# Decoder layer with a state-space scan on eight cores: the head reordered, products of step 1 and six more C products on GpSimd, a tanh one step later

### What is the reference?

```python
# x: (128, 64, 128); inner width 256, 16 states, 4 taps, 64 columns for dt
proj = x @ W_in
raw, gate = jnp.split(proj, 2, axis=-1)
conv = jax.lax.conv_general_dilated(raw, conv_w, ..., feature_group_count=INTER)   # causal, 4 taps
h = jax.nn.silu(conv + conv_b)
ssm_p = h @ W_x
ts, Bmat, C = jnp.split(ssm_p, [DTR, DTR + DST], axis=-1)
dt = jax.nn.softplus(ts @ W_dt + b_dt)
A = -jnp.exp(A_log)
dA = jnp.exp(dt[..., None] * A)
dBu = dt[..., None] * Bmat[:, :, None, :] * h[..., None]
y = _ssm(dA, dBu, C)          # state = dA * state + dBu; y = sum over states of state * C
y = (y + h * D) * jax.nn.silu(gate)
x = _layernorm(x + y @ W_out)
x = _layernorm(x + _xattn(x, ctx_1024, mask, ...))
x = _layernorm(x + jnp.tanh(x @ weight @ aux_weight1 @ aux_weight2 + bias))
```

### Which lines change?

- `x` stays the first load of the SyncE queue; `W_in` moves from ScalarE's queue to SyncE's, behind it, and `A_log` and the small conv vectors move to ScalarE's queue.
- A: ScalarE takes the exponential of `A_log` before it is spread; TensorE spreads it with 4 matmuls of 32 columns, not 16 of 16, and ahead of `raw`; the sign is put into `sel4`, and the passes over `a_rep` for exponential and sign are gone. VectorE's work on A stands ahead of the taps.
- The warming matmuls ahead of `raw0` are two, not one.
- Step 1's products of h and B: ScalarE copies the two spread h from PSUM into `dbu`, GpSimd multiplies them by B; VectorE did both from PSUM. The `WORK` banks follow.
- `tanh_conv(1, 0)` and `(1, 1)` stand behind steps 4 and 5 on ScalarE, not 3 and 4.
- C products of steps 6, 9, 12, 15, 21 and 30 go from VectorE to GpSimd.

```diff
...
     EARLY = 2
-    POOL_C = (3, 17, 19, 22, 23, 25, 27, 29)
+    POOL_C = (3, 6, 9, 12, 15, 17, 19, 21, 22, 23, 25, 27, 29, 30)
 
...
     WORK = {
-        HEAD: [("xtr", 0, 7), ("vec", 0, 6), ("raw0", 0, 4), ("raw1", 0, 5), ("xtr", 1, 7), ("arep", 0, 6), ("gate0", 0, 2),
-               ("gate1", 0, 3), ("gate0", 1, 0), ("gate1", 1, 1), ("ssp", 0, 6), ("hrep0", 0, 7),
-               ("dt0", 0, 5), ("brep", 0, 2), ("hrep1", 0, 4), ("hrep2", 0, 3), ("hrep3", 0, 6), ("dtrep0", 0, 2), ("dtrep1", 0, 7),
-               ("dtrep2", 0, 4), ("dtrep3", 0, 5)],
+        HEAD: [("xtr", 0, 7), ("vec", 0, 6), ("arep", 0, 3), ("raw0", 0, 4), ("raw1", 0, 5), ("xtr", 1, 7), ("gate0", 0, 2),
+               ("gate1", 0, 3), ("gate0", 1, 0), ("gate1", 1, 1), ("ssp", 0, 6), ("hrep0", 0, 7), ("dt0", 0, 4),
+               ("brep", 0, 5), ("hrep1", 0, 3), ("hrep2", 0, 6), ("dtrep0", 0, 2), ("dtrep1", 0, 7), ("hrep3", 0, 4),
+               ("dtrep2", 0, 5), ("dtrep3", 0, 3)],
         0: [("dt1", 0, 6)],
...
 
-    KEEP_WARM = {("raw0", 0): ("raw0", 0, 1), ("sc1", 0): ("pt0", 0, 3), ("pv0", 0): ("pv0", 0, 3), ("pv1", 0): ("pv1", 0, 3), ("pv2", 0): ("pv2", 0, 3),
+    KEEP_WARM = {("raw0", 0): ("raw0", 0, 2), ("sc1", 0): ("pt0", 0, 3), ("pv0", 0): ("pv0", 0, 3), ("pv1", 0): ("pv1", 0, 3), ("pv2", 0): ("pv2", 0, 3),
                  ("pt6", 0): ("pt6", 0, 3), ("pv3", 0): ("pv3", 0, 4), ("x2trb", 1): ("x2trb", 1, 2)}
...
                 sp.dma_start(x_in[:, 0, :, :], x_rows[0]).then_inc(x_loaded[0], 16)
-                sp.dma_start(vec_rows[0:KC, :], t["L0_attn_conv_w"].rearrange("k o c -> (k o) c")).then_inc(vec_in, 16)
-                sp.dma_start(vec_rows[KC:KC + 1, :], row(t["L0_attn_conv_b"], 1)).then_inc(vec_in, 16)
+                sp.dma_start(w_in[:, 0:CH], t["L0_attn_W_in"][:, 0:CH]).then_inc(raw_in, 16)
                 sp.dma_start(x_in[:, 1, :, :], x_rows[1]).then_inc(x_loaded[1], 16)
-                sp.dma_start(a_log[:, :, :], t["L0_attn_A_log"].rearrange("(c p) n -> p c n", p=P)).then_inc(a_in, 16)
+                sp.dma_start(w_in[:, CH:2 * CH], t["L0_attn_W_in"][:, CH:2 * CH]).then_inc(gate_in, 16)
                 for dst, src in ((w_x[:, :, :], t["L0_attn_W_x"].rearrange("(c p) n -> p c n", p=P)),
...
                 if kind == "arep":
-                    pe.wait_ge(a_in, 16)
+                    pe.wait_ge(act_const, 1)
                     pe.wait_ge(dve_const, DVE_SPREAD)
-                    for i in range(NG):
-                        last = mm(bank[:, i * NS:(i + 1) * NS], spread[:, i % (NG // NH2), :], a_log[:, i // (NG // NH2), :],
-                                  start=True, stop=True, skip_group_check=True)
+                    for i in range(NG // NH2):
+                        last = mm(bank[:, i * NH2 * NS:(i + 1) * NH2 * NS], spread[:, i, :],
+                                  a_log[:, :, :].rearrange("p c n -> p (c n)"), start=True, stop=True, skip_group_check=True)
                     last.then_inc(work_ready, 1)
...
 
+                if s == 0:
+                    copy("hrep3", 0, dbu[:, 1, R:2 * R])
                 if s == 1:
                     softplus(0, 1, 0)
                     softplus(0, 1, 1)
                 if s == 2:
                     softplus(0, 1, 2)
                     nc.scalar.preload_act_table_set("exp_and_others")
-                if s in (3, 4):
-                    tanh_conv(1, s - 3)
+                if s in (4, 5):
+                    tanh_conv(1, s - 4)
                 if s == 7:
...
 
-            act.dma_start(w_in[:, 0:CH], t["L0_attn_W_in"][:, 0:CH]).then_inc(raw_in, 16)
-            act.dma_start(w_in[:, CH:2 * CH], t["L0_attn_W_in"][:, CH:2 * CH]).then_inc(gate_in, 16)
+            act.dma_start(a_log[:, :, :], t["L0_attn_A_log"].rearrange("(c p) n -> p c n", p=P)).then_inc(a_in, 16)
+            act.dma_start(vec_rows[0:KC, :], t["L0_attn_conv_w"].rearrange("k o c -> (k o) c")).then_inc(vec_in, 16)
+            act.dma_start(vec_rows[KC:KC + 1, :], t["L0_attn_conv_b"].rearrange("(o n) -> o n", o=1)).then_inc(vec_in, 16)
+            nc.scalar.preload_act_table_set("exp_and_others")
+            act.wait_ge(a_in, 16)
+            A(a_log[:, :, :], a_log[:, :, :], ACT.Exp).then_inc(act_const, 1)
+            copy("xtr", 0, xTp[:, 0, :, KC - 1:])
             nc.scalar.preload_act_table_set("silu_and_others")
-            copy("xtr", 0, xTp[:, 0, :, KC - 1:])
             act.wait_ge(dve_const, DVE_VEC)
...
             nc.scalar.preload_act_table_set("natural_log_exp_and_others")
-            act.wait_ge(dve_const, DVE_A)
-            A(a_rep[:, :, :], a_rep[:, :, :], ACT.Exp).then_inc(act_const, 1)
             for turn in range(3):
                 softplus(0, 0, turn)
-            act.wait_ge(dve_const, DVE_NEG_A)
+            copy("hrep2", 0, dbu[:, 1, 0:R])
+            act.wait_ge(dve_const, DVE_ZERO)
 
...
 
-                dve.wait_ge(softplus_step[c], (g + 1) * 3)
+                dve.wait_ge(softplus_step[c], g * 3 + 3)
                 read_out(V.scalar_tensor_tensor(dt[:, c, :], held(f"dt{c}", g), 0.0, dt[:, c, :], ALU.max, ALU.add),
...
 
-            def early_inputs(s):
-
-                for c in range(2):
-                    read_out(V.tensor_tensor(dbu[:, s, c * R:(c + 1) * R], held(f"hrep{2 * s + c}", 0), b_rep[:, 0, :],
-                                             ALU.mult), f"hrep{2 * s + c}", 0)
+            def early_inputs(c):
+
+                read_out(V.tensor_tensor(dbu[:, 0, c * R:(c + 1) * R], held(f"hrep{c}", 0), b_rep[:, 0, :], ALU.mult),
+                         f"hrep{c}", 0)
 
             def early_dbu(s, c):
 
-                released(dve, f"hrep{2 * s + c}", 0)
+                if s == 0:
+                    released(dve, f"hrep{c}", 0)
+                else:
+                    dve.wait_ge(hb_ready, c + 1)
                 dve.wait_ge(exp_ready, 2 * s + c + 1)
...
             const(V.tensor_reduce(ysel[:, :], ident[:, :].rearrange("p (c i) -> p c i", i=N4), AX.X, ALU.add))
-            const(V.tensor_reduce(sel4[:, :], ident[:, :].rearrange("p (c i) -> p i c", i=N4), AX.X, ALU.add))
+            const(V.tensor_reduce(sel4[:, :], ident[:, :].rearrange("p (c i) -> p i c", i=N4), AX.X, ALU.add, negate=True))
             src = held("vec", 0)[:, 0:NH2 * (KC + 1)].rearrange("p (c k) -> p c k", c=NH2)
             read_out(V.tensor_copy(vec[:, :, :], src), "vec", 0)
             dve.wait_ge(bank_read[bank_of("vec", 0)], reads("vec", 0))
             const(V.memset(unused[:, :], 0.0))
             assert count["consts"] == DVE_VEC
-            earlier_taps(0)
-            earlier_taps(1)
             settle()
-            read_out(V.tensor_tensor(a_all[:, :, :].rearrange("p g (q i) -> p (g q) i", i=N4),
-                                     held("arep", 0)[:, 0:NG * NS].rearrange("p (g i) -> p g i", i=N4),
-                                     sel4[:, :].unsqueeze(1).to_broadcast([P, NG * NQ, N4]), ALU.mult), "arep", 0)
+            rows_a = held("arep", 0)[:, 0:NG * NS].rearrange("p (j c n) -> p c j n", j=NG // NH2, c=NH2)
+            for c in range(NH2):
+                last = V.tensor_tensor(a_all[:, c * (NG // NH2):(c + 1) * (NG // NH2), :].rearrange("p j (q i) -> p j q i", i=N4),
+                                       rows_a[:, c].rearrange("p j (q i) -> p j q i", i=N4),
+                                       sel4[:, :].unsqueeze(1).unsqueeze(1).to_broadcast([P, NG // NH2, NQ, N4]), ALU.mult)
+            read_out(last, "arep", 0)
             released(dve, "arep", 0)
             const(V.tensor_reduce(a_rep[:, :, :].rearrange("p g q -> p (g q)"),
                                   a_all[:, :, :].rearrange("p g (q i) -> p (g q) i", i=N4), AX.X, ALU.add))
             assert count["consts"] == DVE_A
+            earlier_taps(0)
+            earlier_taps(1)
             read_out(V.tensor_copy(ssp[0:SSP, 0, :], held("ssp", 0)[0:SSP, :]), "ssp", 0)
             for g, name in ((0, "gate0"), (1, "gate1")):
                 released(dve, name, 1)
                 const(V.memset(da[:, g, :].rearrange("p (b s) -> p b s", b=NB)[:, :, 0:1], 0.0))
-            dve.wait_ge(act_const, 1)
-            const(V.tensor_scalar(a_rep[:, :, :], a_rep[:, :, :], -1.0, None, ALU.mult))
-            assert count["consts"] == DVE_NEG_A
+            assert count["consts"] == DVE_ZERO
             read_out(V.tensor_copy(b_rep[:, 0, :], held("brep", 0)), "brep", 0)
             released(dve, "brep", 0)
             early_inputs(0)
+            early_inputs(1)
             step_sizes(0, 0)
             step_inputs(0, 0)
-            early_inputs(1)
 
...
                                 ).then_inc(rstd_ready[w], 1)
+
+            released(pool, "brep", 0)
+            for c in range(2):
+                released(pool, f"hrep{EARLY + c}", 0)
+                Q.tensor_tensor(dbu[:, 1, c * R:(c + 1) * R], dbu[:, 1, c * R:(c + 1) * R], b_rep[:, 0, :],
+                                ALU.mult).then_inc(hb_ready, 1)
 
...
```

(5 more changed lines are left out.)

### What does the profiler show before the change?

How to read it: one execution, slowest core, us unless ns; L and a number is a source line. 1 busy time by engine, 2 the same in 40 slices (tenths; PEclk the granted TensorE clock), 3 DMA queues, 4 the chain that set the end, 5 groups by cost and what they waited for, 6 DMA issues and landing times.

```text
span 206.4 us, 3322 instructions; the slowest of 8 cores (202.0 to 206.4 us)
## 1 busy us (share of the span) xinstructions
PE 152.2 (74%) x858; PEld 67.4 (33%) x863; DVE 161.5 (78%) x260; ACT 103.7 (50%) x169; POOL 112.2 (54%) x63
## 2 busy tenths in 40 slices
PE   4899999499259419546653988586669989998960
PEld 1463344023011102204322214232341743576630
DVE  5073599993896999999999999999997559854353
ACT  2149334830638873777474657556660136755110
POOL 1199002659984639886749999996740120032111
PEclk9999999956957976988995599999985999999555
DMA  4700279948945007881189600000110000000001
GB/s 107 210 0 0 65 133 219 201 163 152 207 118 140 0 2 154 240 230 25 20 266 210 139 0 0 0 3 10 23 21 2 2 0 3 0 3 27 24 18 38
DMA packets 15588, 16.37 MB, mean 79 GB/s; under 512 B 4809, under 2 KB 9362, under 8 KB 15570
## 3 DMA queue, kind: packets, MB, share of 16 engines
q1 hardware_dynamic: 15282, 15.89, 32.3%
q10 hardware_dynamic: 288, 0.26, 0.7%
HBM read 6.58 MB, written 0.66 MB: 35 GB/s over the span
## 4 chain that ended last, share of the span: by engine, by line
PE 26%; DVE 26%; issue 16%; SPq 13%; DMA 6%; POOL 5%; ACT 5%; DVEq 1%; POOLq 0%; ACTq 0%
DVE st L983 12%; SPq L293 5%; DVE st L991 5%; SPq L300 5%; POOL dbu L1225 4%; DMA u_rep<-u 3%; PE ps L448 3%; DVE nmax L1034 3%; SPq L307 3%; PE ps L441 2%; DMA x_in<-in_x_dram 2%; PE ps L425 2%; PE ps L612 2%; PE ps L601 2%; PE ps L480 2%
## 5 line engine op out<-in xcount | busy, mean ns | idle before, releaser
L1225 POOL TENSOR_TENSOR dbu<-u_rep,b_rep 128x1024 f32<-128x1024 f32 x30 | 70.3, 2361 | 25.9 <-DMA u_rep<-u 16.9
L983 DVE TENSOR_TENSOR_SCAN st<-ps,dbu 128x512 f32<-128x512 f32 x64 | 74.7, 1207 | 7.0 <-ACT ps L705 6.5
L705 ACT ACTIVATE ps<-dt_rep,a_rep 128x504 f32<-128x504 f32 x60 | 40.5, 683 | 23.1 <-DVE st L983 22.8
L655 PE MATMUL ps<-st,ysel 128*32 128x512 f32 x128 | 29.9, 764 | 11.4 <-DVE st L991 11.4
L991 DVE TENSOR_TENSOR st<-st,ps 128x1024 f32<-128x1024 f32 x24 | 28.6, 1195 | 0.0
L1251 POOL TENSOR_TENSOR rstd<-var_eps,minus_half 128x2 f32<-128x2 f32 (+1 forms) x9 | 7.2, 804 | 34.4 <-DVE var_eps L1008 34.4
L1233 POOL TENSOR_TENSOR st<-st,c_rep 128x1024 f32<-128x1024 f32 x8 | 18.9, 2359 | 4.5 <-DVE st L983 4.5
L601 PE MATMUL ps<-ident,pr 128*128 128x128 f32 x64 | 9.3, 280 | 7.2 <-DVE att L1048 5.7
L693 ACT ACTIVATE prT<-ps 128x512 f32<-128x512 f32 x16 | 9.0, 591 | 9.0 <-PE ps L601 8.1
L655 PEld LDWEIGHTS ps<-st,ysel 128*32 128x32 f32 x128 | 4.1, 119 | 29.1 <-issue 29.0
L776 ACT ACTIVATE pr<-pr 128x1024 f32<-128x1024 f32 x8 | 8.5, 1058 | 6.1 <-DVE pr L1039 6.1
(11 more groups left out here) (153 smaller groups left out, 233.6 us busy)
## 6 DMA issues: line engine op xcount, KB each, us to landing
dt_rep<-dt SPq DMA_DIRECT2D x16, 256.0 KB, 4.7
u_rep<-u SPq DMA_DIRECT2D x16, 256.0 KB, 5.1
c_rep<-bc_rows SPq DMA_DIRECT2D x8, 256.0 KB, 4.9
b_rep<-bc_rows SPq DMA_DIRECT2D x7, 256.0 KB, 4.2
x_in<-in_x_dram SPq DMA_DIRECT2D x2, 256.0 KB, 4.8
w_conv<-in_L_attn_conv_w_dram SPq DMA_DIRECT2D x1, 512.0 KB
ctx_in<-in_ctx_dram SPq DMA_DIRECT2D x2, 256.0 KB, 4.7
k_bd<-kT SPq DMA_DIRECT2D x32, 16.0 KB
```

The source lines that it names most:

```text
L655: last = mm(ps[j * C32:(j + 1) * C32, Y_BANK, :], ysel[:, :], st[:, states(s), c * R:(c + 1) * R], start=False, stop=q == NQ - 1, skip_gro ...
L705: A(da[:, c, :].rearrange("p (b s) -> p b s", b=NB)[:, :, 1:], src.rearrange("p (b s) -> p b s", b=NB)[:, :, 1:], ACT.Exp, scale=a_rep[:, ...
L983: V.tensor_tensor_scan(st[:, states(s), c * R:(c + 1) * R], da[:, c, :], dbu[:, s % NDB, c * R:(c + 1) * R], 0.0, ALU.mult, ALU.add).then_ ...
L1225: Q.tensor_tensor(dbu[:, s % NDB, :].rearrange("p (c r) -> p c r", c=2), u_rep[:, first:first + 2, :], b_rep[:, q, :].unsqueeze(1).to_broa ...
```

### How long did it take before?

| | before |
|---|---|
| time, median of 3 runs | 208.67 us (208.6 to 209.33) |
| profiled execution's own time | 207.96 us |
| its span, slowest core | 206.4 us (cores 202.0 to 206.4) |
| VectorE (DVE) busy | 161.5 us (78%) |
| TensorE (PE) busy | 152.2 us (74%) |
| GpSimd (POOL) busy | 112.2 us (54%) |
| ScalarE (ACT) busy | 103.7 us (50%) |

### Did it help?

The edit saved 3.1% of the run time.

| | before | after |
|---|---|---|
| time, median of 4 runs each | 208.63 us | 201.91 us (201.68 to 202.54) |
| ratio | 1 | 0.9689 (95% interval 0.9637 to 0.9742) |
| span of the slowest core, profiled | 206.4 us | 201.0 us (cores 195.4 to 201.0) |
| mean span of all cores over the runs | 204.4 us (10 runs) | 198.5 us (4 runs) |
| DVE busy | 161.5 us | 154.8 us |

The kernel is 6.7 us faster; 9.0 us had been forecast. The time follows the slowest of eight cores. In some executions the cores of one die show a lower granted clock and the time is longer; the ratios and mean spans leave these out, while the medians in us are over all executions.

The account below looks back on a forecast made before the run. Bound by a TensorE and ScalarE chain up to the first scan, VectorE waiting around 50 us, VectorE almost never idle from 77 to 157 us. 1.8 + 2.4 + 4.8 = 9.0 us, so 199.7 us from 208.67, range 196.8 to 203.5.

Parts of the forecast that it names:

- The head: Ahead of the first scan: four matmuls spreading A ahead of raw bring gates and everything behind them 1.8 us earlier.
- The tanh: Around step 5: a later tanh frees ScalarE's exponentials; of VectorE's 4.50 us idle, 2.4 us come back, as GpSimd takes over.
- The C products: Steps 9, 12, 15, 21, 30: 1.1 us each off full VectorE, less about 0.7 us; step 6 nothing; 4.8 us.
- The loss: Before the scans of steps 24 to 26: GpSimd's room shrinks from some 4 to about 1 us, costing about 0.7 us.
- The rival in which GpSimd's six products of 2.36 us make VectorE wait and eat the gain: GpSimd, 14.2 us fuller, delays step products and y banks, eating both other gains: 210.5 us; chance of slower 0.04.

### Why the time fell into the forecast range, and which terms were off

The kernel went from 208.63 to 201.91 us, 6.7 us, where 9.0 us had been forecast. The main cause of the gain is that GpSimd and not VectorE now multiplies the states by C in six more of the 32 scan steps. With these six products back on VectorE and all else as changed, the kernel took 205.44 us, 4.1 us more by the ratios to the kernel before (0.9886 against 0.9689); the mean span of the cores rose from 198.5 to 202.7 us. The head (all work ahead of the first scan, here with the products of step 1) is the second: with it as before and all else as changed the kernel took 204.02 us (0.9808), 2.5 us more, or 1.9 us by the spans of the slowest cores. The tanh of the second group's convolution, put one step later on ScalarE, added 0.2 us, less than the runs can tell from nothing: with it undone the kernel took 201.82 us (0.9697). These sum to 6.8 us, beside 6.5 us by the ratio. Of the three terms of the forecast one held in size and place, one was worth nothing, and one came near its size by luck.

**The C products: forecast 4.8 us, measured 4.1 us.** The step held. It counted 1.1 us for each of steps 9, 12, 15, 21 and 30, where VectorE was full, less 0.7 us, and nothing for step 6. The median starts of the scans in the kernels with and without the move part by nothing at step 10, 1.1 us at step 11, 2.3 at step 14 and 3.2 at step 17. Step 6 gave nothing, as forecast: ahead of step 8 VectorE waited 2.75 us for ScalarE's exponentials on six of eight cores, where it had waited 1.64 us. The loss was not where it had been put, at steps 24 to 26, where VectorE doesn't wait. Step 15's product gives back a part at step 17, where on four of the eight cores VectorE waits 0.47 to 0.68 us for the exponentials. Near step 19, on three of the eight cores, the sixteen output matmuls run partly at half rate:

```profile
92.47 2.34 DVE L990 TENSOR_TENSOR_SCAN st<-ps,dbu 128x512 f32<-128x512 f32 x2 [0.68 <-ACT ps L705]
...
100.42 0.89 DVE L1009 BATCH_NORM_STATS2 stats<-ps 128x6 f32<-128x128 f32 x4 [1.65 <-PE ps L570]
```

```profile
96.67 3.64 PE L570 MATMUL ps<-w_out,yg 128*128 128x128 f32 x16 [1.83 <-DVE yg L1005]
```

They took 2.02 us on every core before; here the granted clock was 0.58 from 96 to 100 us. Such a wait for these matmuls, over 0.5 us, came on 9 of the 40 cores profiled with the moved products and on none of the 24 without. That speaks for the moved products as its cause; whether it is the late one of step 15 is open, as no run took that one back alone.

The rival in which GpSimd's six products of 2.36 us make VectorE wait and eat the gain did not come true: GpSimd rose from 112.2 to 128.3 us busy, and behind step 6 its products for the scans were there in time, but for one wait of 0.23 us on one core. The Trainium skill, GPSIMD Engine Reference, section Engine selection, calls GpSimd about 2 times slower than VectorE on elementwise work with two inputs. The trace agrees with 2352 against 1195 ns, but what decides here is which of the two has room: GpSimd had some 13 us of idle time between 59 and 103 us, and where VectorE had been full its 1.1 us a product came off the time, but for what steps 17 to 19 gave back.

**The tanh: forecast 2.4 us, measured 0 us.** This is the step that failed. ScalarE's tanh waited for the second group's convolution and held up the exponentials of step 5 behind it. The forecast took VectorE's wait of 4.50 us there from the slowest core, let GpSimd's queue keep 2.1 us of it, and counted the remaining 2.4 us for the change. On that core, with that head, it is right: all cores of the kernel with only the later tanh start step 8 17.5 to 17.6 us behind step 4, while the slowest core before took 19.8 us. Two things were missing. First, three of the eight cores before waited only 1.6 to 2.5 us there; the kernel before with only the later tanh gained 0.7 us in mean span (0.9 us where the C products had moved too) and 0.3% in the time (0.9970, interval 0.9923 to 1.0016). Second, with the new head even that is gone: with the tanh early again and all else as changed the mean span was 198.6 us, against 198.5. The wait stands or falls with the end of the second convolution on TensorE. With the old head TensorE's granted clock was still at 0.60 or less between 46 and 48 us, mostly at 0.50, the lower of its levels of 1.2 and 2.4 GHz, on 19 of 32 profiled cores; with the new one, A's matmuls ahead of raw or behind the gates, on 6 of 32. Between 42 and 44 us it was that low on 24 of 32 with either, so that the stretch comes as often and ends sooner. In it the eight records of the convolution take up to 6.8 us and not 3.7. With the new head and the early tanh the convolution ended 0.1 to 3.5 us behind the start of step 4's scan, not 2.0 to 5.4 us as in the kernel before, and ScalarE's wait was hidden behind GpSimd's on five cores of eight. But it was so on five of eight cores of one kernel with the old head too, the one with only the C products moved: there the clock was low between 46 and 48 us on two cores, against five to seven in the three other executions with that head. So executions of one head differ much, and that the new head ends the stretch of low clock sooner rests on these counts alone; why it would is open.

**The head: forecast 1.8 us, measured 2.5 us in the time and 1.2 us in the mean of the cores,** and not by the way forecast; that the size is near is luck. The matmuls that spread A (the decay rates) over the partitions went ahead of raw (the first projection), so that the gate matmuls, and h with them, would come 1.8 us sooner. The forecast read their sixteen records in the profile, 2.07 us, as sixteen matmuls, and took four of them for 0.5 us, hidden behind ScalarE's copy of x. They are eight float32 matmuls of two records each; the four new ones are eight records and took 1.92 us at the slow rate of the head. Ahead of raw they put it back: it starts 3.88 us behind the transposes of x, where it started 2.04 us behind them, and with these four matmuls behind the gates 2.15 us. VectorE's part of the convolution moved back with raw, and it, no more the gates, then set h. So from the start of the transposes to the first scan it took 22.1 us in the mean of 24 cores with the new head and 22.2 us with the old, leaving out the four very slow cores told of below: the new order itself gained next to nothing. With A's four matmuls behind the gates it took 20.5 us, the kernel took 199.85 us (0.9625), 1.3 us less than the kernel after, and the first scan started at 24.9 us in the median, not 27.3.

What the traces of the new head do show is in two parts. The transposes of x start on average at 4.94 us over 24 cores profiled with it, and at 5.23 us over 32 with the old one (standard errors 0.08 and 0.09 us). And it had no very slow cores: with the old head 4 of 32 cores ran the matmuls for A and most of the gates at half rate (3.43 and 6.04 us for 1.86 and 3.68 us) and started their first scan at 31.3 to 32.2 us, some 4 us late, and the slowest of eight sets the time. That is how 1.2 us in the mean can be more in the time. Both parts are differences between executions that no run isolated, and which line of the head brings them is open. The Trainium skill, TensorE: Matmul & The Clock Gate, section What's actually happening, says that the number of slow matmuls at the start of one and the same kernel varies between runs. The trace agrees, even between the cores of one run: in the kernel before with only the later tanh raw's four records took between 1.96 and 3.75 us.

### What carries over to other kernels?

Before a wait is priced, look at it on every core, and ask what else in the change moves its releaser; a wait that is 4.5 us on the slowest core can be 1.6 us on its neighbour, and if another part of the change shortens the same wait, it is paid once. Count matmuls, not records, and where TensorE is still at its slow rate put the matmuls that the next engine waits for first and the others into a later gap. Work moved to a slower engine with idle time gains what it cost the faster engine only where that one was full and its next wait doesn't grow: of six products of 1.2 us, 7.2 us in all, 4.2 us came off the mean span, and the one at step 6 went into a longer wait for ScalarE.

### What did the hardware show that was not expected?

A small float32 matmul costs by the matmul, not by the column: eight of 16 columns took 1.86 us at the fast rate and 3.43 us at the slow one, four of 32 columns 1.05 and 1.92 us. In the head the granted clock reads 1.00 throughout, while a record of 512 columns takes 0.86 us in one stretch and 0.43 us in the next; that slow rate shows in the durations alone. Its end differs from core to core. Where it came late, the first scan started 26.3 to 26.4 us behind the transposes of x, and 20.8 to 22.9 us behind them on the 28 other cores with that head. The arrival of x differs as much: in the kernel before the transposes start between 4.39 and 6.56 us, and the first scan between 26.3 and 28.7 us.
